# Attention blocks 1 to 6: GpSimd's roots and D terms in another order, LN2 applied one tile later, LN1 moments of the coming block between the last two tiles

## The edit

```diff
 # sync_program
             store_h2(0)
+            load_x_again(e, 10)
             store_h2(1)
-            load_x_again(e, 10)
 # act_program
-                    if b < LASTB and n in (2, 4, 6):
+                    if b == 1 and n in (4, 6):
+                        ln1_apply(nxt + n // 2 - 2)
+                    elif 1 < b < LASTB and n in (2, 4, 6):
                         ln1_apply(nxt + n // 2 - 1)
                     tanh(b, n)
+                if b == 1:
+                    ln1_apply(nxt + 2)
                 if b < LASTB:
                     ln1_apply(nxt + 3)
...
                     load_x_again(e, ahead + 2)
+                    load_x_again(e, ahead + 3)
                 if b < LASTB:
                     ln2_square(4 * b + 3)
-                if ahead < NT:
-                    load_x_again(e, ahead + 3)
 # vector_program
                 ln2_first(g + 1)
+                ln1_stats(8 + g)
                 ln2_apply(g)
                 ln2_apply(g + 1)
-                ln1_stats(8 + g)
                 ln1_stats(9 + g)
             for b in range(1, NBLK):
-                if 1 < b < LASTB:
-                    for t in range(4):
-                        ln1_stats(4 * (b + 1) + t)
                 for g in range(4):
                     for s in range(SL):
...
-                        if b < LASTB and g > 0 and s == 3:
-                            ln2_apply(4 * b + g - 1)
+                        if b < LASTB and g > 1 and s == 0:
+                            ln2_apply(4 * b + g - 2)
...
+                ahead = 4 * (b + 2)
+                if ahead < NT:
+                    ln1_stats(ahead)
+                if b < LASTB:
+                    ln2_apply(4 * b + 2)
+                if ahead < NT:
+                    ln1_stats(ahead + 1)
                 if b < LASTB:
                     ln2_stats(4 * b + 3, 16 * b + 16)
+                if ahead < NT:
+                    ln1_stats(ahead + 2)
+                if b < LASTB:
                     ln2_apply(4 * b + 3)
+                if ahead < NT:
+                    ln1_stats(ahead + 3)
 # gpsimd_program: the D terms of tiles 4 to 7
+            dterm(4, 0)
+            dterm(4, 1)
+            dterm(4, 2)
             ln2_finish(0)
+            dterm(4, 3)
             ln2_finish(1)
-            for quarter in range(4):
-                dterm(4, quarter)
+            dterm(5, 0)
             ln1_finish(8)
+            dterm(5, 1)
+            dterm(5, 2)
             ln1_finish(9)
-            dterm(5, 0)
-            dterm(5, 1)
+            dterm(5, 3)
             ln2_finish(2)
+            dterm(6, 0)
             ln2_finish(3)
-            dterm(5, 2)
-            dterm(5, 3)
+            dterm(6, 1)
             ln1_finish(10)
+            dterm(6, 2)
+            dterm(6, 3)
             ln1_finish(11)
             for quarter in range(4):
-                dterm(6, quarter)
-            for quarter in range(4):
                 dterm(7, quarter)
 # tiles 8 to 15, during blocks 1 and 2
+            dterm(8, 0)
+            dterm(8, 1)
+            ln2_finish(4)
+            dterm(8, 2)
+            dterm(8, 3)
+            ln2_finish(5)
+            dterm(9, 0)
+            dterm(9, 1)
+            ln2_finish(6)
+            dterm(9, 2)
+            ln1_finish(12)
+            dterm(9, 3)
+            ln1_finish(13)
+            ln2_finish(7)
...
+            for gi in (11, 12):
+                for quarter in range(4):
+                    dterm(gi, quarter)
+            dterm(13, 0)
+            dterm(13, 1)
+            ln2_finish(8)
...
+            ln1_finish(17)
+            dterm(15, 3)
+            ln2_finish(11)
 # blocks 3 to 6
-            for b in range(1, LASTB):
+            for b in range(3, LASTB):
                 nxt = 4 * (b + 1)
-                if b > 1:
-                    for t in range(4):
-                        ln1_finish(nxt + t)
-                for t in range(2):
-                    for quarter in range(4):
-                        dterm(nxt + t, quarter)
-                dterm(nxt + 2, 0)
+                if b > 3:
+                    ln1_finish(nxt)
+                    ln1_finish(nxt + 1)
+                    ln2_finish(4 * b - 1)
+                dterm(nxt, 0)
+                dterm(nxt, 1)
+                ln1_finish(nxt + 2)
+                dterm(nxt, 2)
+                dterm(nxt, 3)
+                ln1_finish(nxt + 3)
+                for quarter in range(4):
+                    dterm(nxt + 1, quarter)
+                for quarter in range(4):
+                    dterm(nxt + 2, quarter)
                 ln2_finish(4 * b)
-                dterm(nxt + 2, 1)
-                dterm(nxt + 2, 2)
-                dterm(nxt + 2, 3)
-                ln2_finish(4 * b + 1)
                 dterm(nxt + 3, 0)
                 dterm(nxt + 3, 1)
-                ln2_finish(4 * b + 2)
+                ln2_finish(4 * b + 1)
                 dterm(nxt + 3, 2)
                 dterm(nxt + 3, 3)
-                ln2_finish(4 * b + 3)
+                ln2_finish(4 * b + 2)
+            ln2_finish(4 * LASTB - 1)
```

More of the change, by code:

```diff
@@ new lines, in gpsimd_program @@
+            dterm(8, 1)
[11 more added lines that the diff above has]
+            ln2_finish(7)
+            dterm(10, 0)
+            dterm(10, 1)
+            ln1_finish(14)
+            dterm(10, 2)
+            dterm(10, 3)
+            ln1_finish(15)
+            for gi in (11, 12):
+                for quarter in range(4):
+                    dterm(gi, quarter)
@@ new lines, in gpsimd_program @@
+            dterm(13, 0)
+            dterm(13, 1)
+            ln2_finish(8)
+            dterm(13, 2)
+            dterm(13, 3)
+            ln2_finish(9)
+            dterm(14, 0)
+            dterm(14, 1)
+            dterm(14, 2)
+            ln2_finish(10)
+            dterm(14, 3)
+            dterm(15, 0)
+            ln1_finish(16)
+            dterm(15, 1)
+            dterm(15, 2)
+            ln1_finish(17)
+            dterm(15, 3)
+            ln2_finish(11)
+            for b in range(3, LASTB):
+                nxt = 4 * (b + 1)
+                if b > 3:
[12 more added lines that the diff above has]
+                    dterm(nxt + 2, quarter)
```

## What the kernel has to compute

```python
state = tanh(einsum('bsd,nd->bsn', LN(x), B))          # N = 1024, D_MODEL = 2048
x = x + einsum('bsn,dn->bsd', state, C) + Dv * LN(x)   # attention
h = LN(x)
x = x + down(silu(gate(h)) * up(h))                    # HID = 5632, int32 weights minus 128, scaled
```

## Baseline

| | before |
|---|---|
| median of 3 runs | 3842.39 us (3839.65 to 3852.84) |
| profiled execution, its own time | 3844.77 us |
| its span on the slowest core (core 1) | 3843.2 us |
| spans of the 8 cores | 3797.0 to 3843.2 us |
| TensorE matmul busy | 3706.6 us (96%) |
| VectorE, ScalarE, GpSimd busy | 2023.1, 888.2, 691.3 us |
| TensorE busy, granted clock in 90 to 150 us | 40.41 of 60.00 us, 0.78 |
| the same in 150 to 210 us | 46.86 of 60.00 us, 0.88 |
| the same in 210 to 270 us | 58.31 of 60.00 us, 1.00 |
| GpSimd busy in 210 to 270 us | 46.06 of 60.00 us |
| TensorE idle before L1490, waiting for VectorE's XT / for ScalarE's SFM | 25.9 us / 14.0 us |

### Profiler output for the unedited kernel

The page is one execution under the profiler, slowest core; times in us unless marked ns, Lnnn a source line. Parts: engine busy times, 40 slices in busy tenths (PEclk is TensorE's granted clock), DMA queues, the critical chain, the costliest instruction groups (busy, mean ns, idle before and its releaser), DMA issues.

```text
span 3843.2 us, 51362 instructions; the slowest of 8 cores (3797.0 to 3843.2 us)
## 1 busy us (share of the span) xinstructions
PE 3706.6 (96%) x17136; PEld 1678.3 (44%) x17136; DVE 2023.1 (53%) x3062; ACT 888.2 (23%) x1161; POOL 691.3 (18%) x730
## 2 busy tenths in 40 slices
PE   7699989999999899999999999999999999999998
PEld 3344434444444344444444444444444444444443
DVE  7555536555532247776534365555442655555333
ACT  2233335555510002222210022222100122222000
POOL 5877810000013211110001100000011100000112
PEclk9899999999999999999999999999999999999999
DMA  9577699888889976764256922222468522222656
GB/s 318 156 202 234 181 238 285 260 260 261 263 287 243 268 258 223 255 235 162 101 174 205 259 102 85 86 88 87 148 214 205 189 88 88 88 88 95 210 174 196
DMA packets 321696, 726.41 MB, mean 189 GB/s; under 512 B 137632, under 2 KB 137632, under 8 KB 282912
## 3 DMA queue, kind: packets, MB, share of 16 engines
q1 hardware_dynamic: 260096, 537.45, 45.8%
q10 hardware_dynamic: 39168, 87.62, 7.8%
q0 software_dynamic: 22176, 98.06, 7.2%
HBM read 511.75 MB, written 181.93 MB: 180 GB/s over the span
## 4 chain that ended last, share of the span: by engine, by line
PE 81%; POOL 5%; issue 4%; SPq 4%; DMA 3%; DVE 3%; ACT 0%; POOLq 0%; ACTq 0%; DVEq 0%
PE PS L1499 55%; PE PS L1614 18%; PE PS L1568 5%; SPq L400 3%; DVE BNS L792 2%; POOL TD L1290 2%; POOL XT L1299 2%; DMA LQD<-wdi 2%; PE PS L1477 2%; DMA LQ<-wgi 1%; PE PS L1490 1%; DMA GA<-w_img 1%; POOL RSTDT L1315 0%; SPq L437 0%; DVE BNA L794 0%
## 5 line engine op out<-in xcount | busy, mean ns | idle before, releaser
L1499 PE MATMUL PS<-TR,BB 128*128 128x512 f16 x2816 | 666.8, 380 | 12.7 <-ACT TB L716 12.7
L1499 PE MATMUL PS<-TR,SB 128*128 128x512 f16 x2816 | 665.2, 379 | 5.0 <-ACT TA L709 5.0
L1499 PE MATMUL PS<-T,SB 128*128 128x512 f16 x2816 | 665.2, 379 | 2.1 <-DVE T L881 2.1
L709 ACT ACTIVATE TA<-PS 128x512 f32<-128x512 f32 x176 | 104.9, 596 | 1447.2 <-PE PS L1499 1117.0
L1499 PEld LDWEIGHTS PS<-TR,BB 128*128 128x128 f16 x2816 | 275.8, 98 | 346.1 <-issue 14.8
L1499 PEld LDWEIGHTS PS<-TR,SB 128*128 128x128 f16 x2816 | 275.2, 98 | 338.6 <-issue 7.7
L1499 PEld LDWEIGHTS PS<-T,SB 128*128 128x128 f16 x2816 | 275.5, 98 | 334.6 <-issue 2.9
L1349 POOL TENSOR_TENSOR TMP<-TMPB,TMP 128x512 f32<-128x512 f32 x48 | 69.6, 1482 | 1615.7 <-DVE TMPB L1057 1615.7
L974 DVE TENSOR_TENSOR TA<-TA,TB 128x512 f32<-128x512 f32 x176 | 123.9, 704 | 405.3 <-ACT TB L716 405.3
L1499 PE MATMUL PS<-T,BB 128*128 128x512 f16 x1408 | 332.6, 379 | 0.0
L1490 PE MATMUL PS<-WC,SFM 128*128 128x512 bf16 x1024 | 230.7, 387 | 40.0 <-DVE XT L824 25.9
(11 more groups left out here) (114 smaller groups left out, 4050.5 us busy)
## 6 DMA issues: line engine op xcount, KB each, us to landing
BB<-gu_img SPq DMA_DIRECT2D x132, 1024.0 KB, 4.9
RTR<-w_img SPq DMA_DIRECT2D x120, 512.0 KB, 4.7
LQ<-wui SPq DMA_DIRECT2D x88, 512.0 KB, 5.4
gu_img<-BB POOLq DMA_DIRECT2D x44, 1024.0 KB, 8.8
LQ<-wgi SPq DMA_DIRECT2D x84, 512.0 KB, 7.5
LQD<-wdi SPq DMA_DIRECT2D x42, 1024.0 KB, 13.9
x_d<-XT SPq DMA_DIRECT2D x32, 1024.0 KB, 6.7
GA<-w_img SPq DMA_DIRECT2D x63, 512.0 KB, 6.2
```

Of the source, the lines that this page charges most:

```text
L1499: mm = e.matmul(PS[:, bank, :], weights[:, c * 128:(c + 1) * 128], tokens(c), start=(first and c == 0), stop=(c == 7), skip_group_check=no ...
```

## Forecast, written ahead of the run

TensorE was taken to bound the kernel (96% busy). Block 1's waits, 25.7 us, and 4 us of lower clock made 30 us; with 5 us net in blocks 2 to 6, 3842 - 35 = 3807 us, between 3796 and 3822.

## Measured

The edit saved 1.2% of the run time.

| | before | after |
|---|---|---|
| median of the runs on the first chip | 3847.61 us | 3801.46 us |
| ratio after to before, with its 95% interval | | 0.9883 (0.9854 to 0.9912) |
| the same two kernels on another chip | 3851.84 us | 3807.28 us, ratio 0.9907 (0.9875 to 0.9938) |
| profiled execution, span of the slowest core | 3843.2 us | 3791.7 us |
| start of block 2 (B phase), median of the 8 cores | 188.95 us | 158.5 us |

By the ratios the kernel is 45 us faster on the first chip (34 to 56 us) and 36 us on the second (24 to 48). The medians hold an execution or more on either side in which cores ran at a lower granted clock, so the ratios, which leave those out, are what to go by. In the traces 33.3 us of it lie in attention, 30.5 of them before block 2 starts. A block lasts 55.25 us where TensorE never waits and its granted clock is 1.00.

What follows compares the result with a forecast made beforehand.

Steps and rivals of the forecast that it cites:

- Two waits of TensorE in block 1: At 134 us for the block's tanh and at 168 us for an evacuation; both expected to go, 25.7 us.
- 4 us of lower clock behind them: Matmuls right after TensorE's pauses in block 1 run slower; without the pauses another 4 us are saved.
- the second wait: Block 1, 168 us: TensorE waits 13.14 us for an evacuation, VectorE being held by a late LN2 root; expected to go.
- this sum: Block 1: 12.6 + 13.1 us of TensorE's pauses plus 4 us of clock, 30 us in all.
- the applies put behind the last tanh: Block 1, ScalarE: LN1 applies needing GpSimd's late products no longer delay the tanh; TensorE's 12.57 us pause goes.
- the first wait: Block 1, 134 us: TensorE waits 12.57 us for tanh while ScalarE sits in an LN1 apply; expected to go.
- 5 us net in blocks 2 to 6: Earlier moments let D terms start in the B phase, saving some of 3 us a block, less GpSimd's lateness.
- 42 us of GpSimd's work a block: GpSimd needs four tiles of 10.6 us a block, so it was said to still have slack.
- The strongest way to the other side: GpSimd falls behind TensorE from block 1; 6 us in each of six blocks, end 3843 us; within 0.3% had 0.07.
- The feed-forward part only shifts: After attention: the feed-forward part was expected only to move in time; no gain counted there.

Runs made afterwards that it cites:

- block 1's part of the change alone: Kernel before with the new GpSimd, ScalarE and VectorE order up to tile 7 and x tile 10 loaded earlier; block 7 starts at 462.4 us, median core span 3799.3 us.

## Review

### Why the prediction was right

The prediction (3807 us, 35 us faster) was right in direction and size: 3801.46 us and 45 us were measured on the first chip, 3807.28 us and 36 us on a second. The main cause is GpSimd's order, and VectorE's moments that feed it. GpSimd's D terms start at 97 us instead of 108, it no longer rests for LN1 moments (58.7 us from 100 to 480 us before, 1.2 from 97 to 283 after), and the small roots that other engines wait for no longer stand behind long D terms; attention then ends 33 us earlier. Put back alone in the changed kernel, the late roots delay block 2 by 17.8 us and block 7 by 7.9, the late start of the D terms by 9.7 and 8.7. With block 1's part of the change alone block 7 starts 14.6 us later than with all of it.

Point by point:

- **Two waits of TensorE in block 1, 25.7 us, and 4 us of lower clock behind them, 30 us in all.** Right: block 2 starts 30.5 us earlier (188.95 to 158.5 us), with 2.90 us left of the second wait, and the granted clock of block 1 is 1.00 where it was 0.81 in the mean. In the kernel before, the matmuls right behind each wait started 0.427 us apart (1.2 GHz) and the later ones 0.216 (2.4 GHz). The Trainium skill, page "TensorE: Matmul & The Clock Gate", section "What's actually happening", says that the array runs throttled when idle and that activity releases it; the trace agrees, 0.81 over the stretch with the waits of 12.57 and 13.14 us and 1.00 without them.
- **That this sum stands by itself.** Wrong, and this is the step that failed: the prediction added up 30 us as the yield of the changes in block 1 and only 5 us as that of the order behind it. With block 1's part alone block 2 starts nearly as early, at 159.2 us, but TensorE then waits 12.44 us in block 2 for a tanh that stands behind late LN1 roots, and the gain at block 7 is 18.7 us. The other 14.6 come from what changes from the end of block 1 on, LN1 moments and roots placed earlier above all; what the later LN2 applies add to it was not tested. The total came out near because the two parts were made together.
- **That the applies put behind the last tanh remove the first wait, 12.57 us.** Right in part: with that order of ScalarE alone put back, TensorE waits 5.60 us for the tanh, so the rest of the wait is gone by GpSimd's earlier products. It is worth little in the end: block 7 then starts 0.4 us later by the medians, and 0.5 to 1.6 where the same four cores are compared with either trace of the changed kernel. And the apply that stays in front of ScalarE's square is behind the 2.90 us that TensorE still waits.
- **5 us net in blocks 2 to 6, with GpSimd late by some us in blocks 2 and 3.** The mechanism was right, the size was 2.7 us (33.2 at block 7 less 30.5 at block 2). Blocks 4 and 5 do last 55.25 us against 58.6 before. But blocks 2 and 3 last 61.7 and 62.0 us on the slowest core, over 6 us more than TensorE needs, because GpSimd is still behind and works for 58 and 60 us in them. The prediction counted 42 us of GpSimd's work a block, D terms alone; with the roots it is busy for 45.7 to 47.5 us. With GpSimd's adds of tiles 8 to 19 cut short both last 55.25 us and block 7 comes 14.5 us earlier.
- **The strongest way to the other side: GpSimd falls behind and costs 6 us in each of six blocks.** The 6 us came, in two blocks of the six. GpSimd needs about 46 us for a block's tiles and TensorE 55.25 us for a block. From 97 us to the end of block 3 GpSimd has four blocks' worth to do in three of TensorE's, 184 us against 166; those 18 us are lost in blocks 1 to 3, and from then on it is level and costs nothing.
- **The feed-forward part only shifts.** Open in its last few us. From the last B matmul on, the kernel before takes 3301.2 us in its one trace (median of its cores), the changed kernel 3287.2 and 3295.4 us in two runs, and five variants 3286.0 to 3299.0 us with no order by when attention ended. An effect of the change there is not shown, and one of up to 14 us is not ruled out.

### What to carry to other kernels

An engine that is busy for three quarters of a block can still set the pace of a pipeline, if others wait for small results that stand in its queue behind long ones, or if it waits at a point where it has other work ready. Look at which engine runs without a pause over the stretch, ask for its work in the order in which others need it, and start its long work before the first thing that it must wait for: two roots of 0.55 us placed first held back the whole pipeline by 8.7 us. And don't add up waits: a wait that is removed while the same engine stays behind comes back in the next block (12.44 of the 30 us here), and a wait that is added before blocks that wait for another engine anyway costs little (of 5.60 us here at most 1.6 were left at the start of block 7).

### What the runs showed of the hardware

GpSimd and VectorE hold each other up. The timeline of the changed kernel, core 7, GpSimd and VectorE's LN2 applies (L868 to H2T):

```profile
109.61 3.11 DVE L868 TENSOR_SCALAR H2T<-XT,MEANT,RSTDT 128x2048 f16<-128x2048 f32 x2
110.33 2.43 POOL L1290 TENSOR_TENSOR RSTDT<-VART,NEGH 128x1 f32<-128x1 f32 x1
...
149.07 1.17 POOL L1302 TENSOR_TENSOR TD<-HTM,DBC 128x512 f32<-128x512 f16 x1
150.71 1.27 POOL L1311 TENSOR_TENSOR XT<-XT,TD 128x512 f32<-128x512 f32 x1
152.12 1.96 POOL L1302 TENSOR_TENSOR TD<-HTM,DBC 128x512 f32<-128x512 f16 x1
...
167.04 1.35 DVE L868 TENSOR_SCALAR H2T<-XT,MEANT,RSTDT 128x2048 f16<-128x2048 f32 x1
...
175.39 1.27 POOL L1311 TENSOR_TENSOR XT<-XT,TD 128x512 f32<-128x512 f32 x1
175.80 1.94 DVE L868 TENSOR_SCALAR H2T<-XT,MEANT,RSTDT 128x2048 f16<-128x2048 f32 x1
176.80 1.96 POOL L1302 TENSOR_TENSOR TD<-HTM,DBC 128x512 f32<-128x512 f16 x1
```

A root of one column takes 2.43 us when it starts inside two LN2 applies, and ends as they end (112.7 us); with no apply beside it, it takes 0.55 us. The product that starts at 152.12 us, inside the apply of 150.85 to 153.06 shown above, takes 1.96 us instead of 1.17. It goes the other way too. The apply at 167.04 us, which starts while GpSimd has no product or add under way, takes 1.35 us. Those at 150.85 and 175.80 us start inside an add with 1.13 and 0.86 us of it left, and take 2.21 and 1.94 us: 0.86 and 0.59 us longer. So the one that comes second waits for most of what is left of the other. On this core 21 of the 28 LN2 applies overlap a product or an add, so most of them cost the engine that sets the pace 0.8 to 1.0 us, and often themselves as much. The Trainium skill, page "SBUF — State Buffer", section "SBUF: two separate sides", calls the port pair that the two engines share "an exclusive lock, not a bandwidth split": whichever starts first has it for the whole instruction, where VectorE's is in a mode that uses both its ports or has two inputs in SBUF. These rows agree with it.
